# A graph attention layer with residual norm: limits on SyncE's loads, later standard deviations, and a new order in the first steps

**Trace summary.** One profiled execution on the slowest core, in us unless ns is written; L12 is line 12 of the kernel. 1 busy time (PEld: TensorE's weight loads), 2 busy tenths in 40 slices (PEclk: granted clock), 3 DMA queues, 4 the chain that ended last, 5 costly groups with the idle time before them and its releaser, 6 DMA issues.

```text
span 943.5 us, 8404 instructions
## 1 busy us (share of the span) xinstructions
PE 925.2 (98%) x2513; PEld 453.3 (48%) x2513; DVE 903.8 (96%) x1621; ACT 513.4 (54%) x265; POOL 45.8 (5%) x94
## 2 busy tenths in 40 slices
PE   7899999999999999999999999999999999999996
PEld 6544444444444444444444444444444444444785
DVE  3799999999999999999999999999999999999995
ACT  3765474654637465463755646466463746546350
POOL 3000000000100000000000000000000000000000
PEclk9999999999999999999999999999999999999998
DMA  9999999999999999999999999999999999999800
GB/s 270 314 347 349 348 312 345 285 347 291 339 325 294 345 263 349 279 324 337 274 347 265 352 290 316 346 261 348 257 350 306 301 347 259 345 274 338 271 13 15
DMA packets 276420, 281.63 MB, mean 298 GB/s; under 512 B 10080, under 2 KB 272736, under 8 KB 276368
## 3 DMA queue, kind: packets, MB, share of 16 engines
q1 hardware_dynamic: 136496, 136.14, 50.1%
q10 hardware_dynamic: 136192, 135.55, 49.7%
q0 software_dynamic: 3680, 9.34, 2.9%
HBM read 276.76 MB, written 4.23 MB: 298 GB/s over the span
## 4 chain that ended last, share of the span: by engine, by line
PE 90%; DMA 6%; ACT 2%; DVE 1%; issue 1%; ACTq 0%; SPq 0%; DVEq 0%
PE acc L907 81%; DMA adj_sb<-in_adj_dram 5%; PE proj L916 3%; PE acc L916 3%; PE turned L933 2%; ACT mask_sb L422 1%; DMA x_sb<-in_x_dram 1%; PE proj L867 1%; PE proj L875 0%; PE turned L875 0%; ACTq L300 0%; ACT whv L455 0%; PE acc L886 0%; DVE whv L636 0%; DVE pt L623 0%
## 5 line engine op out<-in xcount | busy, mean ns | idle before, releaser
L907 PE MATMUL acc<-pt,whv 128*128 128x512 f32 x1920 | 828.2, 592 | 1.9 <-DVE pt L623 1.9
L623 DVE SCALAR_TENSOR_TENSOR pt<-rho,q,mask_t 128x512 f32<-128x512 f32 x1024 | 699.5, 735 | 8.3 <-PE acc L907 6.5
L907 PEld LDWEIGHTS acc<-pt,whv 128*128 128x128 f32 x1920 | 362.9, 190 | 455.8 <-issue 371.2
L422 ACT ACTIVATE mask_sb<-adj_sb 128x4096 uint8<-128x4096 int32 x127 | 456.0, 3610 | 152.7 <-DVE mask_t L598 108.3
L598 DVE STREAM_TRANSPOSE mask_t<-mask_sb 128x512 uint32<-128x512 uint32 x256 | 179.6, 701 | 0.0
L505 ACT ACTIVATE std<-mv,eps_sb 128x4 f32<-128x4 f32 (+1 forms) x17 | 5.0, 297 | 183.3 <-DVE mv L708 183.3
L385 POOL DMA_DIRECT2D out_dram<-o_sb x60 | 29.6, 499 | 527.7 <-ACT o_sb L513 527.7
L916 PE MATMUL proj<-pt,whv 128*128 128x256 f32 x128 | 37.1, 379 | 0.0
L916 PE MATMUL acc<-pt,whv 128*128 128x256 f32 x128 | 36.9, 379 | 0.0
L513 ACT ACTIVATE o_sb<-y,shift,rstd 128x128 f32<-128x128 f32 x61 | 25.2, 482 | 20.8 <-DVE shift L718 20.8
L916 PEld LDWEIGHTS acc<-pt,whv 128*128 128x128 f32 x128 | 24.2, 190 | 3.7 <-issue 0.5
(11 more groups left out here) (77 smaller groups left out, 111.1 us busy)
## 6 DMA issues: line engine op xcount, KB each, us to landing
adj_sb<-in_adj_dram ACTq DMA_DIRECT2D x256, 512.0 KB, 14.2
adj_sb<-in_adj_dram SPq DMA_DIRECT2D x256, 512.0 KB, 13.1
rho<-rho_dram POOLq DMA_DIRECT2D x15, 256.0 KB, 6.4
out_dram<-o_sb POOLq DMA_DIRECT2D x60, 64.0 KB, 5.3
x_sb<-in_x_dram SPq DMA_DIRECT2D x13, 128.0 KB, 9.0
x_sb<-in_x_dram POOLq DMA_DIRECT2D x11, 128.0 KB, 8.5
x_sb<-in_x_dram ACTq DMA_DIRECT2D x8, 128.0 KB, 9.0
out_dram<-o_sb SPq DMA_DIRECT2D x6, 32.0 KB, 1.7
```

The lines of the kernel that those rows point to most:

```text
L422: nc.scalar.activation(words, bits, ACT.Relu, scale=MASK_SCALE).then_inc(mask_ready, 1)
L623: nc.vector.scalar_tensor_tensor(out=pt[:, n % PR, :], in0=rho[:, g % 2, :], scalar=q[:, t:t + 1], in1=mask_bytes[w % MT][:, :, k], op0=AL ...
L907: nc.tensor.matmul(acc[g % 2][:, :], whv[:, t, 0:D], pt[:, n % PR, :], start=t == 0, stop=t == RT - 1).then_inc(pt_used, 1)
```

**Timings so far.**

| | us |
|---|---|
| median of 3 runs | 946.67 (946.24 to 948.63) |
| profiled execution, its own time | 945.33 |
| profiled execution, span of the trace | 943.5 |
| TensorE (PE) busy | 925.2 (98%) |
| VectorE (DVE) busy | 903.8 (96%) |
| ScalarE (ACT) busy | 513.4 (54%) |
| bytes moved | 281.63 MB, mean 298 GB/s |

**Task.**

```python
Wh = x @ W                                    # x: 8192 x 128, W: 128 x 128
e = leaky_relu((Wh @ a[:128])[:, None] + (Wh @ a[128:])[None, :], 0.2)
mask = (adj > 0) | eye(N)                     # adj: 8192 x 8192 float32
alpha = softmax(where(mask, e, -9e15), axis=1)
out = layernorm(x + alpha @ Wh)               # over the last axis
```

**Modification.** SyncE's load of a slot's quadrant now waits until the same quadrant of the slot before has landed, for which quadrants 0 and 1 get semaphores of their own. ScalarE loads two more pieces of x in place of SyncE, and issues its loads of slots 0 to 4 at other places. In each group the square root moves from the fifth to the seventh mask and the normalisation from the seventh to the eighth. At the beginning TensorE turns the identity 32 times in place of 12, and the maximum's spread stands ahead of the broadcast score product. The last of the 16 steps (`HELD`) is taken out of the loop and done among the first numerators; in the last steps of the loop the numerators stand ahead of the scaling, and two numerators in place of three are made there.

```diff
-    EARLY = 3
+    EARLY = 2
+    HELD = NX - 1
@@ loads
+        def scalar_loads_x(u, b):
+            return b == 2 or b == 1 and SHIFT // 2 <= u < SHIFT
         def load_adj(queue, s, b):
-            queue.dma_start(adj_sb[...], adj_piece(s, b, 0, CQ)).then_inc(adj_in[s % AR], 16)
+            landed = adj_sp_in[b][s % AR] if b < 2 else adj_in[s % AR]
+            queue.dma_start(adj_sb[...], adj_piece(s, b, 0, CQ)).then_inc(landed, 16)
+        def wait_adj(engine, s):
+            for b in range(2):
+                engine.wait_ge(adj_sp_in[b][s % AR], 16 * (s // AR + 1))
+            engine.wait_ge(adj_in[s % AR], 16 * 2 * (s // AR + 1))
@@ sync
-                    if not pool_loads_x(u, b):
+                    if not pool_loads_x(u, b) and not scalar_loads_x(u, b):
                         load_x(nc.sync, u, b, x_in[u])
...
                 for b in range(2):
+                    if s > 0:
+                        sp.wait_ge(adj_sp_in[b][(s - 1) % AR], 16 * ((s - 1) // AR + 1))
                     load_adj(nc.sync, s, b)
@@ scalar
             for u in range(1, NX // 2):
-                load_x(nc.scalar, u, 2, x_in[u])
-            for b in range(2, Q):
-                load_adj(nc.scalar, 0, b)
+                for b in (1, 2):
+                    if scalar_loads_x(u, b):
+                        load_x(nc.scalar, u, b, x_in[u])
...
             copy_x(0)
             copy_x(1)
+            load_next(0)
             copy_x(2)
-            for t in range(NX):
+            for t in range(HELD):
                 raise_scores(t)
                 if 0 < t < NX - 2:
                     copy_x(t + 2)
-                if t == 1:
+                if t == 3:
                     act.wait_ge(row_ready, 1)
                     nc.scalar.activation(rho[:, 0, :], rho[:, 0, :], ACT.Exp, ...).then_inc(rho_first, 1)
-                elif t == 3 or t == 4:
-                    load_next(1, range(t - 1, t))
+                elif t == 5 or t == 8:
+                    load_next(1, range(2, 3) if t == 5 else range(3, Q))
                 elif t == 7:
                     raise_q(0, NX // 2)
-                elif t == 8 or t == 9:
-                    load_next(2, range(t - 6, t - 5))
+                elif t == 11 or t == 13:
+                    load_next(2, range(2, 3) if t == 11 else range(3, Q))
                 if 9 <= t < 9 + LU * PIECES:
                     first_mask((t - 9) // PIECES, (t - 9) % PIECES)
-                elif t == 13 or t == 14:
-                    load_next(3, range(t - 11, t - 10))
+            mask(1)
+            load_next(3)
+            raise_scores(HELD)
             raise_q(NX // 2, NX // 2)
+            load_next(4)
...
-            for m in range(1, MASKS):
+            for m in range(2, MASKS):
                 mask(m)
                 load_next(m + AR - 1)
...
-                elif g > 0 and c == 4:
-                    std_of(g - 1)
-                elif g > 0 and c == 6:
-                    normalise(g - 1, range(K))
-                elif g == LOOK and c == 7:
+                elif g == LOOK and c == 5:
...
+                elif g > 0 and c == 6:
+                    std_of(g - 1)
+                elif g > 0 and c == 7:
+                    normalise(g - 1, range(K))
@@ vector
             take_projection(0)
-            dve.wait_ge(shift_ready, 1)
-            dve.wait_ge(s_psum, 1)
-            nc.vector.tensor_scalar(rho[:, 0, :], s_ps, top[:, :], 0.0, ALU.add, ALU.max).then_inc(row_ready, 1)
-            for t in range(1, NX):
+            for t in range(1, HELD):
                 keep_scores(t)
+                if t == HELD - EARLY - 1:
+                    transpose_mask(0)
+                elif t >= HELD - EARLY:
+                    numerators(t - (HELD - EARLY))
                 take_projection(t)
-                if t == NX - EARLY - 1:
-                    transpose_mask(0)
-                elif t >= NX - EARLY:
-                    numerators(t - (NX - EARLY))
+                if t == 2:
+                    dve.wait_ge(shift_ready, 1)
+                    dve.wait_ge(s_psum, 1)
+                    nc.vector.tensor_scalar(rho[:, 0, :], s_ps, top[:, :], ...).then_inc(row_ready, 1)
...
-                if g == 0 and t == 10:
+                if g == 0 and t == 3:
+                    keep_scores(HELD)
+                elif g == 0 and t == 9:
+                    take_projection(HELD)
+                elif g == 0 and t == 10:
                     scores_of_rows()
@@ tensor
-            idle_turns(12)
+            idle_turns(32)
             transpose_x(0)
             transpose_x(1)
             pe.wait_ge(wext_ready, 3)
             project_x(0)
-
-            nc.tensor.matmul(s_ps, w_ext[:, D:D + 1].broadcast_to([P, P]), xt[0], ...).then_inc(s_psum, 1)
             transpose_x(2)
             pe.wait_ge(tmaxp_ready, 1)
             nc.tensor.transpose(tmax_ps, tmax_p[:, :].broadcast_to([P, P]), ident[:, :]).then_inc(tmax_spread, 1)
-            for t in range(1, NX):
+            nc.tensor.matmul(s_ps, w_ext[:, D:D + 1].broadcast_to([P, P]), xt[0], ...).then_inc(s_psum, 1)
+            for t in range(1, HELD):
                 project_x(t)
                 if t + 2 < NX:
                     transpose_x(t + 2)
...
-                if n == 26:
+                if n == 0:
+                    project_x(HELD)
+                elif n == 26:
                     pe.wait_ge(rhocol_ready, 1)
```

More of the change, by code:

```diff
@@ L178, in gat_resnorm_kernel @@
         adj_in = [sem(f"adj_in{k}") for k in range(AR)]
+        adj_sp_in = [[sem(f"adj_sp_in{b}_{k}") for k in range(AR)] for b in range(2)]
         zeroed = sem("zeroed")
@@ L299, in load_adj @@
         def load_adj(queue, s, b):
-            queue.dma_start(adj_sb[quadrant(b), s % AR, :, :], adj_piece(s, b, 0, CQ)).then_inc(adj_in[s % AR], 16)
+            landed = adj_sp_in[b][s % AR] if b < 2 else adj_in[s % AR]
+            queue.dma_start(adj_sb[quadrant(b), s % AR, :, :], adj_piece(s, b, 0, CQ)).then_inc(landed, 16)
+        def wait_adj(engine, s):
+            for b in range(2):
+                engine.wait_ge(adj_sp_in[b][s % AR], 16 * (s // AR + 1))
+            engine.wait_ge(adj_in[s % AR], 16 * 2 * (s // AR + 1))
         def store_last(queue, p, b):
@@ L416, in mask @@
             def mask(m):
-                act.wait_ge(adj_in[m % AR], 16 * Q * (m // AR + 1))
+                wait_adj(act, m)
                 if m >= MB:
@@ L424, in first_mask @@
             def first_mask(l, piece):
-                act.wait_ge(adj_in[0], 16 * Q)
+                wait_adj(act, 0)
                 rows = slice(piece * (K * Q // PIECES), (piece + 1) * (K * Q // PIECES))
@@ L438, in copy_x @@
                 nc.scalar.copy(xt[t % XT], tr[t % TR]).then_inc(xt_ready, 1)
[L440 to L448, removed]
             def raise_scores(t):
@@ L649, in _ @@
             take_projection(0)
-            dve.wait_ge(shift_ready, 1)
-            dve.wait_ge(s_psum, 1)
-            nc.vector.tensor_scalar(rho[:, 0, :], s_ps, top[:, :], 0.0, ALU.add, ALU.max).then_inc(row_ready, 1)
-            for t in range(1, NX):
+            for t in range(1, HELD):
                 keep_scores(t)
+                if t == HELD - EARLY - 1:
+                    transpose_mask(0)
+                elif t >= HELD - EARLY:
+                    numerators(t - (HELD - EARLY))
                 take_projection(t)
-                if t == NX - EARLY - 1:
-                    transpose_mask(0)
-                elif t >= NX - EARLY:
-                    numerators(t - (NX - EARLY))
+                if t == 2:
+                    dve.wait_ge(shift_ready, 1)
+                    dve.wait_ge(s_psum, 1)
+                    nc.vector.tensor_scalar(rho[:, 0, :], s_ps, top[:, :], 0.0, ALU.add, ALU.max).then_inc(row_ready, 1)
             def scores_of_rows():
@@ L884, in _ @@
             project_x(0)
-            nc.tensor.matmul(s_ps, w_ext[:, D:D + 1].broadcast_to([P, P]), xt[0],
-                             start=True, stop=True).then_inc(s_psum, 1)
             transpose_x(2)
@@ L890, in _ @@
             nc.tensor.transpose(tmax_ps, tmax_p[:, :].broadcast_to([P, P]), ident[:, :]).then_inc(tmax_spread, 1)
-            for t in range(1, NX):
+            nc.tensor.matmul(s_ps, w_ext[:, D:D + 1].broadcast_to([P, P]), xt[0],
+                             start=True, stop=True).then_inc(s_psum, 1)
+            for t in range(1, HELD):
                 project_x(t)
```

**Forecast.** The end was taken to move with the start of VectorE's unbroken run of numerators, near 35 us. Gains of 2.4 + 1.1 = 3.5 us gave 946.7 - 3.5 = 943.2 us, range 940.0 to 947.2.

**Outcome.** Change in run time: +40.6%.

The changed kernel takes 1331.3 us (median of 4 runs, 1326.95 to 1333.04) where the kernel before took 946.45 us beside it: a ratio of 1.406, 95% interval 1.402 to 1.410.

The account below looks back on a forecast made before the run.

Parts of the forecast that it names:

- the sentence that gave it nothing: Whole kernel: SyncE's limits act on transfers, which have slack in the 75 to 118 us body; effect on the time: nothing.
- The other side: SyncE held one slot ahead, ScalarE's halves later, slots one to three late, VectorE waiting for masks: 949.5 us; slower 0.13.
- The later standard deviations: Each group's later square root and normalisation: act on ScalarE, which has slack in the body; effect on the time: nothing.
- The beginning: Before VectorE's unbroken numerators near 35 us: an earlier start of that run shortens the kernel by 3.5 us.
- The first step: Up to the first bound at 14.2 us: 32 turns keep TensorE's clock high, product behind maximum; about 3 us earlier.
- The second term: First piece of mask, at 27.39 us: needs x and first slot, hardly before 25 us; 2.4 us left of 3.
- The third: Last steps and first numerator at 34.98 us: numerators ahead of scaling fill VectorE's waits, held step moves away; about 1.1 us.

**Why the prediction was wrong.**

The forecast was 943.2 us (940.0 to 947.2), from a beginning 3.5 us shorter. Measured: 1331.3 us.

**The main cause is SyncE's limit, and the failing step is the sentence that gave it nothing because the transfers had slack.** The limit lets two of SyncE's loads be outstanding, as each waits for the same quadrant of the slot before. With it alone added, the kernel took 1295 us, 348 of the 385 us that the whole change costs. The slack was real but held on a condition: the transfers moved 348 GB/s at their fastest against 312 to 316 in the body, with both queues' packets alternating for most of the time. SyncE's loads write partitions 0 to 63 and ScalarE's 64 to 127. One half takes about 216 GB/s: with the loads alone, one queue whose loads write 32 partitions each moved 206 to 216 GB/s, the same source spread over all partitions 350, and two alternating queues into one half 207. Holding SyncE to two outstanding loads leaves some two of each queue; the queues then take turns, one half at a time, and a slot takes 9.75 us where the body needs one every 6.98. With four of SyncE's loads allowed, the kernel took 1043 us.

Beside this, in the Trainium skill the page "SBUF — State Buffer", section "Door 1: The DMA port swizzle", states that partitions 0 to 63 reach only eight of sixteen ports, the same eight as 0 to 31, at 27.2 GB/s a port: about 218 GB/s. The measured 216 agrees. In the Trainium skill the page "DMA: Bandwidth & Descriptors", section "Queues, rings and completion order", has a transfer engine take the queues in turn packet by packet, a packet there being 9 to 17 descriptors typically and 64 at most. With the loads alone and four outstanding a queue the trace agrees: 51% of its packets of 1 KB follow one of the other queue. With two, 6% do (219 GB/s), and a turn lasts 4.8 us, two whole loads or 64 packets of 1 KB an engine: if such a packet is a descriptor, that is far above the typical size and just at the ceiling. What ends a turn stays open.

**The other side was named, but priced at 949.5 us.** It had SyncE held one slot ahead, slots one to three late and VectorE waiting for masks, and took that for a cost of the first three slots, 2.8 us in all. The mechanism runs in all 128 slots and cost 348 us by itself. To size it, one needs the rate at which a queue moves when the two do not alternate, and the forecast read it from no stretch. The trace of the kernel before has it: these are its rates in 400 to 440 us, 1 us each, and for the first six the queues' packets do not alternate evenly.

```profile
GB/s 235 213 206 232 207 237 349 348 344 382 382 367 348 349 343 346 347 352 341 350 345 344 346 350 343 354 345 344 346 345 375 327 346 345 346 350 348 344 347 345
```

From 36 to 880 us, in the 101 us in which one queue had at least nine in ten of the packets of 1 KB, these moved 211 GB/s; in the 655 us in which each queue had at least four in ten, 332.

**The later standard deviations were given nothing too, and this was probably the second miss.** Without the limit, the changed kernel still took 1037 to 1103 us in eight runs; the kernel before with the later deviations alone took 1018 to 1072 in four. The rate then falls along the run, from 326 or 327 GB/s at 118 to 236 us to between 246 and 262 at 708 to 826, and not at once. In the kernel before ScalarE waited 183 us in all for the variances, off the critical path; it looked like waste. The kernel before itself took 1012 us or more in 13 of 24 runs, so what the later place adds is shown as a tendency (12 of 12 runs). Its mechanism is open: with the deviations at their old place and SyncE held to four loads the rate fell as well, to 251 GB/s at 590 to 708 us, although ScalarE's pauses were there.

**The beginning.** It was to give 3.5 us. With the limit and the later deviations undone, the rest of the change cost 4 to 5 us (950.6 us, ratio 1.0051). The first step was right: the 32 turns bridge to x, eight transposes then take 1.04 us where they took 1.97, which is the faster of TensorE's two levels, and the first exponential comes 3.3 us earlier (3 forecast). The second term was mis-sized: the first piece of mask was to come 2.4 us earlier and came 0.4, after a wait of 3.1 us for its load. Bytes alone had given 25 us as its earliest start; in the kernel before the slot had landed at 25.9 us, and with ScalarE's two loads of it issued at 7.9 and 8.7 us in place of 6.9 it landed at 26.6. TensorE idled for 3.2 us meanwhile, and its next eight projections took 2.06 us instead of 1.06: the clock had fallen again (0.86 of full granted in 24 to 36 us). The third, 1.1 us for numerators ahead of the scaling and the held step, held in size: the first numerator came 1.5 us earlier, 1.1 us more than the mask. What failed after it is the step from VectorE's start to the end: TensorE waited 2.2 us at 62 us and 3.1 us at 107 us for ScalarE, whose instructions stood behind masks that waited for loads, and its clock was 0.96 of full in 75 to 118 us. In that stretch VectorE fell from 42.75 to 37.27 us busy: it no longer set the pace. This is read from one trace; the parts of the new beginning, ScalarE's first loads at new places among them, were not tried apart.

**What to carry to other kernels.**

A transfer rate read from a trace holds for the mix of loads in flight there; before a limit on outstanding loads, look at what each queue writes and at what rate it moves alone. Where one queue's loads fill one half of the partitions and the other's the other half, the full rate needed both in flight at all times (347 GB/s against 219); loads spread over all partitions kept 348 GB/s with two outstanding a queue, with the loads alone and not tried in a whole kernel. An engine's idle wait off the critical path is not surely free to move: moving this one took nothing from the path and went with a loss of 70 us or more, for a reason that stays open.

**What the runs showed of the hardware.**

- The 16 transfer engines show a busy share of 1.1 at 215 GB/s as at 348: the share does not tell the two apart, the time of a packet does (86 and 51 ns for 1 KB).
- A load into 32 partitions starts fast: with the loads alone, the first 300 or so packets after a pause took 46 ns each, then some 85.
- With one or two loads into 32 partitions outstanding a queue, loads were served one after the other, 2.4 us for 512 KB; with three or four, two at a time in 3.0 us the pair. Why the queues do not alternate at two is open.
- One or two of a load's sixteen shares can lag the others: by up to 14 or 15 us in three traces whose rate fell along the run, by up to 7.8 us in one whose rate held. What starts it is open.
